# A two-layer graph network on one core: where the first expert network's matmuls run, and where the last layer's attention output is added

## The chip, the cores and the metric

One core of one Trainium2 chip runs the whole program. The metric is the device time of one execution in microseconds (us): 3282.89 is the median of three executions before the change (3281.58 to 3283.08). The engines are TensorE (PE in the profile, with its weight loads as PEld), VectorE (DVE), ScalarE (ACT), GpSimd (POOL), which here issues the indirect gathers, and SyncE (SP), which issues the other transfers.

## The reference, cut to what matters

The input x is 3125 nodes by 256 features, with 50,000 edges. Layer 0 is a block of graph attention (two convolutions), a linear attention and a routed expert network whose gate comes from a third small graph attention over 2048 of the nodes and 32,768 edges. Layer 1 is a graph attention, a linear attention (mix) over normed heads, a batch norm and a second expert network. The part the change touches:

```
# layer 0, expert network: 4 experts, every node through every expert
scores = layernorm(graph_attention(x, W_gat, edges)).mean(heads)   # the gate
w = softmax(top2(scores)); g[e] = w where expert e was chosen, else 0
out = sum_e g[e] * (gelu(x @ W1[e] + b1[e]) @ W2[e] + b2[e])
x = x + out
# layer 1
n = norm(x)
h = n @ W                          # into the graph attention's table
mix = n @ BD, BD built from U^T U of the heads' normed values
x = x + 2 * n + mix                # the additions that move
x = x + batchnorm(graph_attention(h, edges))
```

The kernel pads the nodes to 25 tiles of 128.

## The kernel before, in words

**Graph attention** (`edges` on DVE from L969, `gat` on ACT from L1572 and on PE from L1975, the gathers on POOL at L686). It runs four times, g = 0 to 3. Edges come in batches of 16 slots of 128 edges. POOL issues 16 indirect gathers a batch into one of three row buffers, two batches ahead of the sums. A batch has eight steps; a step multiplies two slots with one-hot matrices and DVE adds the result to the node sums in `arena` (`add_up`, L1091). While batch n is summed, batch n+1 is prepared: its scores are copied (`sE`, from the gathered rows), turned, scanned for maxima (L738), carried over the slots (`chain`), and its weights exponentiated; the last piece of that is `ratio` (L1060). One round of this is a `period` on each engine. g = 2 is the gate's small attention: 18 batches, narrow sums.

**The first expert network** is computed beside g = 2. A unit is one expert on one block of five tiles, so there are 20 units. A unit is eight `up` groups (L1953: two matmuls of 320 columns, the gelu on ACT at L1569, one PSUM bank, 2) and five `down` groups (L1963: four matmuls of 256 columns, bank 3, the bias added on DVE in `y_sum`, L1167). Unit 0's `up` groups run ahead of the loop; then each period of g = 2 does the `up` groups of unit n+1 and the `down` groups of unit n (`expert`, L2051). Each matmul in fp32 shows as two records. The result of a unit goes to DRAM (`y_store`, L531), as the gates are not known yet. Behind the attention DVE computes the gates (`finish`, then L1325 to L1364), the last units end, SP reads all units back in five loads (`y_load`, L536) and DVE multiplies each with its gate and adds it to X (`y_combine`, L1169 and L1173). `score_weights`, `norm_stats` and `norm` follow, and `merged` (L1932) turns the normed tiles and multiplies them with W for g = 3.

**The last layer's mix.** DVE centers and squares the heads of the normed x (L1384 to L1388), scales them (U, L1401), scales X (L1403); PE forms U's context product (L2142); DVE builds `BD` (L1416 to L1420); PE multiplies 25 tiles (`mix1o`, L2192) and DVE adds them to X (L1423). Only then are the sums cleared (L991) and the first batch's steps of g = 3 taken. Its third row buffer overlaps `XT3`, the turned tiles that the mix reads, so POOL's third gather waits for all of the mix.

Each engine follows its own written order and the engines wait for one another by semaphores; `hid_free` counts gelus, `y_out` sums of `down` groups, `bank_free` emptied banks.

```
def expert(n, ups=(), downs=()):
    if g == 2:
        for k in downs:
            down(n, k)
        for m in ups:
            up(n + 1, m)
```

## Time and profile before

| | us |
|---|---|
| median of 3 executions | 3282.89 |
| the profiled execution, device time | 3277.55 |
| its span, first to last instruction | 3275.7 |
| PE busy | 2229.8 (68%) |
| DVE busy | 1937.8 (59%) |
| POOL busy | 1621.1 (49%) |
| ACT busy | 932.4 (28%) |
| mean granted TensorE clock | 0.808 |

Busy time is the union of an engine's instructions. The granted clock is a share of 2.4 GHz: 1.00 is 2.4 GHz, 0.50 is 1.2 GHz, and the mean over a stretch says how long each of the two held. In the timeline a row is start, duration, engine, line, operation, output<-input, shape and count; in brackets the engine's idle time just before it, and what ended that. Of POOL only the handling of a gather shows as busy (0.95 us), with 0.30 us to the next as "issue".

### The profile page before, as it was taken

To read this page: it belongs to the slowest core of one execution; us is meant where nothing else is said; L and a number is where in the kernel's file an instruction comes from. 1 tells how busy PE (TensorE), PEld (TensorE's weight loads), DVE (VectorE), ACT (ScalarE), POOL (GpSimd) and SP (SyncE) were. 2 spreads that over 40 slices of the span, in tenths; PEclk is the share of its full clock that TensorE was granted. 3 is DMA by queue.
4 is the path that set the end of the run, shared out by engine and by line. 5 is a ranking of instruction groups with operands and counts; after the bars stand their busy time and mean duration, and the time that the engine had idled before them with its cause. 6 is when DMAs were issued, how large, how long until landed. Compare 5 with 4: busy or idle time off the path is not lost.

```text
span 3275.7 us, 43279 instructions
## 1 busy us (share of the span) xinstructions
PE 2229.8 (68%) x11313; PEld 1646.5 (50%) x11314; DVE 1937.8 (59%) x5173; ACT 932.4 (28%) x2434; POOL 1621.1 (49%) x1674
## 2 busy tenths in 40 slices
PE   2786377677774777777579999972567777774343
PEld 1364255455553555555457777752445555553333
DVE  6645477777773545445724444439767777778533
ACT  0330122212223555555424444421122222210122
POOL 0003377777706777777055666300557777740033
PEclk8897588878877888888659999986777888886567
DMA  3212344444414444444032222114334444420245
GB/s 112 82 43 63 81 128 131 129 127 131 129 32 144 132 132 132 133 131 125 6 93 52 65 54 52 37 57 162 112 99 130 132 132 131 131 71 0 53 135 162
DMA packets 175390, 326.23 MB, mean 100 GB/s; under 512 B 36838, under 2 KB 116889, under 8 KB 175027
## 3 DMA queue, kind: packets, MB, share of 16 engines
q0 software_dynamic: 75360, 188.47, 21.7%
q1 hardware_dynamic: 99924, 136.46, 13.4%
q8 instruction: 53, 0.87, 0.1%
q14 instruction: 53, 0.43, 0.0%
HBM read 279.26 MB, written 45.54 MB: 99 GB/s over the span
## 4 chain that ended last, share of the span: by engine, by line
PE 43%; DVE 24%; issue 11%; POOL 10%; DMA 5%; ACT 4%; DVEq 2%; SPq 1%; POOLq 0%; ACTq 0%
PE PS L2047 17%; POOL arena L686 9%; PE PS L1959 6%; PE PS L1971 6%; DVE arena L1070 4%; PE PS L1862 3%; PE PS L1928 3%; DMA arena<-tab,idx 2%; DVE arena L1091 2%; DVE MA L738 1%; PE PS L1949 1%; DVE keys L761 1%; DVE X L1173 1%; DVE MX L738 1%; PE PS L2142 1%
## 5 line engine op out<-in xcount | busy, mean ns | idle before, releaser
L686 POOL DMA_INDIRECT arena<-tab,idx x1608 | 1559.0, 970 | 1347.0 <-issue 769.0
L2047 PE MATMUL PS<-arena,oneh 128*128 128x272 f32 (+1 forms) x3216 | 986.5, 465 | 165.5 <-DVE arena L1070 82.7
L2047 PEld LDWEIGHTS PS<-arena,oneh 128*128 128x128 f32 x3216 | 700.0, 237 | 394.2 <-DVE arena L1070 122.8
L1091 DVE TENSOR_TENSOR arena<-arena,PS 128x272 f32 (+1 forms) x804 | 315.6, 392 | 209.4 <-PE PS L2047 109.9
L1070 DVE TENSOR_TENSOR arena<-arena,PS 128x512 f32<-128x512 f32 (+1 forms) x584 | 296.6, 560 | 34.1 <-DVE MX L738 8.8
L1552 ACT ACTIVATE oneh<-PS 128x1024 f32<-128x1024 bf16 x204 | 208.8, 1024 | 370.2 <-PE PS L1990 360.2
L1862 PE MATMUL PS<-ident,arena 128*128 128x128 f32 (+2 forms) x447 | 81.4, 331 | 267.7 <-DVEq L735 127.4
L1959 PE MATMUL PS<-arena 128*128 128x320 f32 x640 | 220.9, 470 | 23.7 <-ACT arena L1569 21.8
L738 DVE TENSOR_TENSOR_SCAN MA<-flN,sS 128x128 f32<-128x128 bf16 x102 | 43.4, 426 | 327.2 <-ACT sS L1552 327.2
L1971 PE MATMUL PS<-arena 128*128 128x256 f32 x800 | 201.9, 397 | 10.3 <-ACT arena L1569 7.9
L1862 PEld LDWEIGHTS PS<-ident,arena 128*128 128x128 f32 (+2 forms) x447 | 66.0, 171 | 283.4 <-issue 149.8
L1990 PE MATMUL PS<-identB,onehT 128*128 128x128 bf16 x1632 | 129.1, 224 | 83.7 <-DVE onehT L999 48.1
L1633 ACT ACTIVATE arena<-arena 128x256 f32<-128x256 f32 x440 | 185.8, 495 | 0.0
L1971 PEld LDWEIGHTS PS<-arena 128*128 128x128 f32 x800 | 150.5, 198 | 34.6 <-ACT arena L1569 8.3
L1569 ACT ACTIVATE arena<-PS,b1T 128x320 f32<-128x320 f32 x160 | 84.3, 527 | 265.6 <-PE PS L1959 263.5
L1552 ACT ACTIVATE arena<-PS 128x256 f32<-128x256 f32 (+4 forms) x304 | 101.2, 396 | 192.8 <-PE PS L1862 97.1
L1990 PEld LDWEIGHTS PS<-identB,onehT 128*128 128x128 bf16 x1632 | 102.5, 99 | 105.7 <-issue 89.1
L1959 PEld LDWEIGHTS PS<-arena 128*128 128x128 f32 x640 | 116.6, 199 | 72.1 <-ACT arena L1569 36.2
L1167 DVE TENSOR_TENSOR arena<-PS,arena 128x256 f32<-128x256 f32 x100 | 42.3, 423 | 151.9 <-PE PS L1971 151.5
L1552 ACT ACTIVATE carry<-PS 128x2 f32<-128x2 f32 x102 | 17.6, 172 | 392.7 <-PE PS L2012 392.7
L2005 PE MATMUL PS<-ident,MA 128*1 128x128 f32 x204 | 44.4, 304 | 111.2 <-DVEq L735 111.2
L1862 PE MATMUL PS<-ident,MX 128*128 128x128 f32 x102 | 35.9, 352 | 106.4 <-DVEq L735 106.4
(353 smaller groups left out, 3016.2 us busy)
## 6 DMA issues: line engine op xcount, KB each, us to landing
onehT<-rel_rows_m SPq DMA_DIRECT2D x84, 512.0 KB, 4.0
arena<-tab,idx POOLq DMA_INDIRECT x1608
y_units<-arena SPq DMA_DIRECT2D x20, 640.0 KB, 5.6
arena<-y_units SPq DMA_DIRECT2D x5, 2560.0 KB, 12.7
tab<-arena SPq DMA_DIRECT2D x15, 660.0 KB, 3.4
onehT<-rel_rows_f SPq DMA_DIRECT2D x18, 512.0 KB, 4.4
xs<-arena SPq DMA_DIRECT2D x1, 7168.0 KB, 37.5
arena<-xs SPq DMA_DIRECT2D x14, 512.0 KB, 4.2
```

The costliest lines, as they stand in the source:

```text
L686: pool.indirect_dma_start(out=R[:, j, u, 0:c + 8], out_offset=None, in_=tab[g], in_offset=bass.IndirectOffsetOnAxis(ap=idx[:, j, u:u + 1], ...
L738: return v.tensor_tensor_scan(out_, d0, d1, init, o0, o1)
L1070: tt(r, r, w.unsqueeze(3).to_broadcast((P, 2, H8, c // 8)), ALU.mult).then_inc(S("scaled"), 1)
L1091: tt(a, a, b, ALU.add).then_inc(S("step_done"), 1)
L1552: return act(out_, in_, ACT.Copy)
L1633: ins = act(R[:, j, u, 0:c], R[:, j, u, 0:c], ACT.Copy, scale=R[:, j, u, c:c + 1])
L1862: return pe.transpose(out_, in_, ident[0:k, 0:k])
L1928: ins = mm(bank(kk)[:, 0:n], XT[:, k, t * P:(t + 1) * P], rhs(k), start=(k == 0), stop=(k == 1))
L1959: ins = mm(bank(2)[:, 0:320], W1e[:, e, k, f * P:(f + 1) * P], XT[:, k, b * TOK + hf * 320:b * TOK + (hf + 1) * 320], start=(k == 0), stop ...
L1971: ins = mm(bank(3)[:, 0:C], hh[:, u % 2, f, k * P:(k + 1) * P], W2e[:, u % EXP0, f, :], start=(f == 0), stop=(f == 3))
L1990: ins = pe.transpose(bank(4).bitcast(BF16)[:, u * P:(u + 1) * P], onehT[:, j, (h * G + u) * P:(h * G + u + 1) * P], identB[:, :])
L2047: ins = mm(to, oneh[:, u // G, u % G, :], R[:, j, u, 0:c + 16], start=(u % 2 == 0), stop=(u % 2 == 1))
```

## The change

Of the first expert network, nine units run beside g = 2 in place of nineteen: a period with an even number does the eight `up` groups of unit n/2, one with an odd number the five `down` groups of that unit. No unit runs ahead of the loop. Eleven units (9 to 19) follow behind the attention, the ten from unit 10 on with the gates known: their `down` results take two banks for `up` and three for `down`, and DVE adds each tile, times its gate, to X at once (`y_direct`). The ten units before them (0 to 9) go through DRAM as before, and are added between (`y_add`, one for two direct tiles). The statistics and the norm of the blocks are put between those too. In the last layer, the centerings of the heads come first and the squares second, X is scaled on ACT, the context product is taken block by block as U is scaled, and the mix runs in 14 groups of up to four half-tiles between the steps of the first batch of g = 3. `XT3` is in two halves, of which only the first overlaps the third row buffer.

```diff
+        LOOP, EARLY = 9, 10
+        def up_bank(u, m):
+            return bank(2 if u < LOOP else (2, 4)[m % 2])
+        def down_bank(u, k):
+            return bank(3 if u < LOOP else (3, 0, 1)[(TB * (u - LOOP) + k) % 3])
...
-        XT3 = arena[:, 22304:22304 + 2 * T * P].rearrange("p (k n) -> p k n", k=2)
+        XT3 = [arena[:, o:o + T * P] for o in (22304, 26656)]
...
@@ POOL
                     if g == 3 and j == NB - 1:
-                        pool.wait_ge(S("mix1_added"), 1)
+                        pool.wait_ge(S("bank_full"), BASE["mix1o"][0] - 5 + MIXG)
...
@@ SP, y_load
+                if u < 2:
+                    sp.wait_ge(S("step_done"), steps_before(3) + 4)
                 else:
-                    sp.wait_ge(S("y_used"), b - 2)
+                    sp.wait_ge(S("y_used"), u - 1)
...
@@ DVE
+            def y_add(u):
+                v.wait_ge(S(f"ld_y{u % 2}"), 16 * (u // 2 + 1))
+                t, e = u // EXP0 * TB, u % EXP0
+                L.all([stt(out=X[:, t + k, :], in0=yC[u % 2][:, k, :], scalar=gates[:, t + k, e:e + 1], in1=X[:, t + k, :],
+                           op0=ALU.mult, op1=ALU.add) for k in range(TB)])
                 tell("y_used")
+            def y_direct(u, k):
+                n, t, e = TB * u + k, u // EXP0 * TB + k, u % EXP0
+                y = yD[:, n % 3, :]
+                v.wait_ge(S("y_full"), n + 1)
+                tt(y, down_bank(u, k)[:, 0:C], b2e[e // 2][:, e % 2 * C:(e % 2 + 1) * C], ALU.add).then_inc(S("y_out"), 1)
+                v.wait_ge(S("y_out"), n + 1)
+                L(stt(out=X[:, t, :], in0=y, scalar=gates[:, t, e:e + 1], in1=X[:, t, :], op0=ALU.mult, op1=ALU.add))
...
-            for k in range(TB):
-                y_sum(UNITS - 1, k)
-            for b in range(T // TB):
-                y_combine(b)
-            score_weights(3, *GATS[3])
-            norm_stats()
-            norm(1, XN)
...
+            tiles = [(u, k) for u in range(EARLY, UNITS) for k in range(TB)]
+            last = len(tiles) - TB
+            for n, (u, k) in enumerate(tiles):
+                y_direct(u, k)
+                if n % 2 and n // 2 < EARLY:
+                    y_add(n // 2)
+                if n == last - 8:
+                    x_stats(*range(T // TB - 1))
+                if n == last - 4:
+                    score_weights(3, *GATS[3])
+                if n == last - 1:
+                    x_rstd(1, slice(0, T - TB))
+                if last <= n < last + 3:
+                    norm_block(n - last, XN)
+            x_stats(T // TB - 1)
+            norm_block(T // TB - 2, XN)
+            x_rstd(2, slice(T - TB, T))
+            norm_block(T // TB - 1, XN)
...
+            def mix_add(i):
+                a, q = i // MIXG, i % MIXG
+                w = slice(4 * q, min(4 * q + 4, T))
+                x = X[:, w, a * P:(a + 1) * P]
+                if not i:
+                    v.wait_ge(S("hstd_ready"), 2)
+                v.wait_ge(S("bank_full"), BASE["mix1o"][0] + i - 4)
+                tt(x, x, bank(i % 4)[:, 0:(w.stop - w.start) * P].rearrange("p (t c) -> p t c", c=P), ALU.add
+                   ).then_inc(S("bank_free"), 1)
...
@@ DVE, edges
                 onehots(0, 0)
                 onehots(0, 1)
+                if lead:
+                    lead()
+                    clear()
                 targets(0)
+                beside(0, 1, 2)
                 row_max(0)
+                beside(3, 4, 5)
                 chain(0)
                 edge_logits(0)
+                beside(6, 7, 8)
                 edge_max(0)
+                beside(9, 10, 11)
                 logits(0, 0)
+                beside(12, 13)
                 ratio(0)
...
@@ ACT
+                for t in range(T):
+                    ins = act(X[:, t, :], X[:, t, :], ACT.Identity, scale=rowsum[:, t:t + 1], bias=rowsum[:, 32 + t:33 + t])
...
@@ PE
                     if g == 2:
-                        for k in downs:
-                            down(n, k)
-                        for m in ups:
-                            up(n + 1, m)
+                        for k in downs if n % 2 else ():
+                            down(n // 2, k)
+                        for m in ups if n % 2 == 0 else ():
+                            up(n // 2, m)
...
+            pe.wait_ge(S("oneh_copied"), 2 * batches_before(3))
+            pe.wait_ge(S("step_done"), steps_before(3) + 4)
+            for m in range(8):
+                up(LOOP, m)
+            for u in range(LOOP, UNITS - 1):
+                up(u + 1, 0)
+                for k in range(4):
+                    down(u, k)
+                    up(u + 1, 2 * k + 1)
+                    if k < 3:
+                        up(u + 1, 2 * k + 2)
+                down(u, 4)
             for k in range(TB):
                 down(UNITS - 1, k)
+            pe.wait_ge(S("y_out"), TB * UNITS)
             merged(3, nodes(R4), 11, "norm_block", C + 16)
```

The order of the program's instructions shows the moves at two places. First TensorE in a period of the third attention (g = 2), from the turn of the scores on. Before, L1959 is `up`, L1971 `down`, L2047 a pair of steps:

```order
L1862 MATMUL PS<-ident,sE 128x128
L1971 MATMUL PS<-arena 128x256 x4
L2005 MATMUL PS<-ident,MA 1x128
L2006 MATMUL PS<-ident,MB 1x128
L1959 MATMUL PS<-arena 128x320 x2
L2047 MATMUL PS<-arena,oneh 128x32 x4
L1971 MATMUL PS<-arena 128x256 x4
L1959 MATMUL PS<-arena 128x320 x2
L2012 MATMUL PS<-ones,carries 128x1 x2
L1990 MATMUL PS<-identB,onehT 128x128 x8
L1959 MATMUL PS<-arena 128x320 x2
L1862 MATMUL PS<-ident,MX 128x128
```

The same stretch of a period with an odd number in the changed kernel, where L2065 is `down`, L2146 the steps, L1956 a turn, L2104 and L2105 the row ends, L2111 the carries and L2089 the one-hots' turn:

```order
L1956 MATMUL PS<-ident,sE 128x128
L2065 MATMUL PS<-arena 128x256 x4
L2104 MATMUL PS<-ident,MA 1x128
L2105 MATMUL PS<-ident,MB 1x128
L2146 MATMUL PS<-arena,oneh 128x32 x4
L2065 MATMUL PS<-arena 128x256 x4
L2111 MATMUL PS<-ones,carries 128x1 x2
L2089 MATMUL PS<-identB,onehT 128x128 x8
L1956 MATMUL PS<-ident,MX 128x128
```

The `up` groups are gone from it; in a period with an even number they stand at the same places and the `down` groups are gone.

Second, TensorE from the context product to the first batch's scale in the last layer. Before, the mix (L2192) stands in one piece ahead of the attention:

```order
L2142 MATMUL PS<-arena 128x129 x50
L2186 MATMUL PS<-MA,ones 128x128
L2186 MATMUL PS<-MB,ones 128x128
L2192 MATMUL PS<-BD,arena 128x128 x50
L1990 MATMUL PS<-identB,onehT 128x128 x16
L346 TENSOR_LOAD steps_m
```

In the changed kernel, behind the targets' product, its 50 matmuls (L2311) stand between the turn of the scores (sE), the row ends (L2104, L2105), the carries (L2111), the turn of the maxima (MX) and the scale (L2136):

```order
L2311 MATMUL PS<-BD,arena 128x128 x12
L1956 MATMUL PS<-ident,sE 128x128
L2311 MATMUL PS<-BD,arena 128x128 x12
L2104 MATMUL PS<-ident,MA 1x128
L2105 MATMUL PS<-ident,MB 1x128
L2311 MATMUL PS<-BD,arena 128x128 x9
L2111 MATMUL PS<-ones,carries 128x1 x2
L2311 MATMUL PS<-BD,arena 128x128 x12
L1956 MATMUL PS<-ident,MX 128x128
L2311 MATMUL PS<-BD,arena 128x128 x5
L2136 MATMUL PS<-rho,oneh 128x8
```

DVE's additions to X stand between the same steps, three or two at a time.

## Rows read from the trace of the kernel before

**Rows 1.** Busy time, calls, clock, DMA share by stretch: second loop, ahead, third loop
```profile
1029.20:1578.10 548.90, 397.03 (x2039) 284.45 (x2040) 274.26 (x808) 278.88 (x726) 400.07 (x415) 0.84 0.45 127
1653.50:1673.60 20.10, 12.52 (x49) 7.38 (x49) 2.70 (x5) 5.09 (x7) 15.42 (x16) 0.50 0.88 301
1697.40:2128.70 431.30, 423.15 (x2496) 333.30 (x2497) 183.72 (x728) 180.21 (x369) 240.77 (x254) 0.99 0.22 51
```

**Rows 2.** Line L1060, once a batch: second layer's loop, then the third's
```profile
L1060 DVE SCALAR_TENSOR_TENSOR rho<-rho,seams x28: 145/147/173, 1029.2 to 1578.1; 1x8 f32<-1x8 f32 x28
...
L1060 DVE SCALAR_TENSOR_TENSOR rho<-rho,arena x18: 145/148/153, 1697.4 to 2128.7; 1x8 f32<-1x8 f32 x18
```

**Rows 3.** Timeline ahead of the third loop
```profile
1653.61 0.94 POOL L686 DMA_INDIRECT arena<-tab,idx  x1 [96.28 <-ACT idx L1552]
...
1668.59 2.50 PE L1959 MATMUL PS<-arena 128*128 128x320 f32 x4 [0.62 <-ACT arena L1569]
...
1672.85 0.94 POOL L686 DMA_INDIRECT arena<-tab,idx  x1 [0.30 <-issue]
...
1687.75 0.40 ACT L1552 ACTIVATE sE<-arena 128x128 f32<-128x128 f32 x1
```

**Rows 4.** Timeline, second layer: the first batch's last gather and the copy of its scores
```profile
1018.07 0.95 POOL L686 DMA_INDIRECT arena<-tab,idx  x1 [0.30 <-issue]
...
1019.68 0.42 ACT L1552 ACTIVATE sE<-arena 128x128 f32<-128x128 f32 x1 [0.93 <-DMA arena<-tab,idx]
```

**Rows 5.** Timeline, third loop: the first gather of a batch
```profile
1825.69 0.94 POOL L686 DMA_INDIRECT arena<-tab,idx  x1 [5.64 <-ACT idx L1552]
```

**Rows 6.** Timeline from the last sum of the third attention to the last units
```profile
2152.82 0.19 DVE L1091 TENSOR_TENSOR arena<-arena,PS 128x32 f32 x1 [0.20 <-DVE arena L1091]
...
2162.72 1.34 PE L1959 MATMUL PS<-arena 128*128 128x320 f32 x4 [1.59 <-ACT arena L1569]
...
2163.90 1.89 PE L1971 MATMUL PS<-arena 128*128 128x256 f32 x8
...
2165.62 1.24 PE L1959 MATMUL PS<-arena 128*128 128x320 f32 x4
...
2177.02 2.50 PE L1959 MATMUL PS<-arena 128*128 128x320 f32 x4 [5.39 <-ACT arena L1569]
...
2193.16 3.78 PE L1971 MATMUL PS<-arena 128*128 128x256 f32 x8 [7.90 <-ACT arena L1569]
```

**Rows 7.** Timeline: the first of the additions back, and the merged pass's start
```profile
2211.19 8.37 DVE L1173 SCALAR_TENSOR_TENSOR X<-arena,gates,X 128x256 f32<-128x256 f32 x20
...
2274.28 3.90 PE L1862 MATMUL PS<-ident,arena 128*128 128x128 f32 x20 [63.47 <-DVEq L735]
```

**Rows 8.** Groups by line, 2153 to 2386 us (busy, mean ns | idle), then line L1070
```profile
L1173 DVE SCALAR_TENSOR_TENSOR X<-arena,gates,X 128x256 f32<-128x256 f32 x100 | 41.4, 480 | 4.2 <-DMA arena<-y_units 3.2
...
L924 DVE TENSOR_SCALAR arena<-X,mv,rstd 128x256 f32<-128x256 f32 x25 | 8.5, 409 | 0.6 <-DVE arena L924 0.6
...
L1167 DVE TENSOR_TENSOR arena<-PS,arena 128x256 f32<-128x256 f32 x11 | 4.7, 425 | 32.8 <-PE PS L1971 32.5
...
L1070 DVE TENSOR_TENSOR arena<-arena,PS x584: 177/680/690, 384.2 to 2943.9; 128x512 f32<-128x512 f32 x147, 128x32 f32<-128x32 f32 x48
```

**Rows 9.** Timeline of the last layer, from U's scaling to the first rescale
```profile
2317.45 0.94 POOL L686 DMA_INDIRECT arena<-tab,idx  x1 [216.02 <-ACT idx L1552]
...
2318.39 8.05 DVE L1401 TENSOR_TENSOR arena<-arena,zz 128x1280 f32<-128x1280 f32 x5
...
2326.55 14.63 PE L2142 MATMUL PS<-arena 128*128 128x129 f32 x100 [22.17 <-DVEq L735]
...
2346.73 14.18 PE L2192 MATMUL PS<-BD,arena 128*128 128x128 f32 x100 [3.73 <-DVEq L735]
...
2363.08 5.72 DVE L991 MEMSET arena<- 128x6800 f32 x1 [1.59 <-issue]
...
2386.54 0.42 DVE L1080 SCALAR_TENSOR_TENSOR arena<-PS,arena 128x256 f32 x1 [0.30 <-issue]
```

More of the change, by code:

```diff
@@ L923, in norm @@
                 for b in range(T // TB):
-                    L.all([ts(dst[:, t, :], X[:, t, :], mv[:, t, 0:1], rstd[:, t:t + 1], ALU.subtract, ALU.mult)
-                           for t in range(b * TB, (b + 1) * TB)])
-                    tell("norm_block")
+                    norm_block(b, dst)
                 tell("xn_ready")
@@ L1317, in _ @@
             edges(2, *GATS[2])
-            def two_sums():
-                y_sum(UNITS - 2, 0)
-                y_sum(UNITS - 2, 1)
-            finish(2, *GATS[2], between=two_sums)
+            finish(2, *GATS[2])
             O16 = Av(16)[:, :, 0:16]
@@ L1402, in _ @@
                 tell("u_ready")
-            L.all([ts(X[:, t, :], X[:, t, :], twice[:, t:t + 1], shift[:, t:t + 1], ALU.mult, ALU.add) for t in range(T)])
             v.wait_ge(S("ld_mix1"), 16 * 6)
@@ L1677, in gat @@
                 one_hots(0, 1)
-                if g == 2:
-                    for m in range(8):
-                        gelu(0, m)
                 break_rows(0)
@@ L1695, in gat @@
                 scale(es.batches - 1, (es.batches - 1) % NB, range(es.last))
-                gelu_of(es.batches - 1, *range(8))
-                gelu_of(es.batches, 0)
+                if g == 2:
+                    for m in range(5):
+                        gelu(LOOP, m)
                 s.wait_ge(S("fin_z"), g + 1)
@@ L1800, in _ @@
             gat(2, *GATS[2])
-            for m in range(1, 5):
-                gelu(UNITS - 1, m)
+            for m in range(5, 8):
+                gelu(LOOP, m)
+            for m in range(2):
+                gelu(LOOP + 1, m)
             s.wait_ge(S("rvar_ready"), 1)
@@ L1805, in _ @@
             tell("rstd_ready")
-            gelu(UNITS - 1, 5)
-            gelu(UNITS - 1, 6)
+            for m in range(2, 7):
+                gelu(LOOP + 1, m)
             s.wait_ge(S("gate_z"), 1)
@@ L1979, in gat, with beside @@
                 base, k = BASE[LAST_PASS[g]]
-                pe.wait_ge(S("bank_free"), base + k)
+                def beside(*groups):
+                    if mixed:
+                        for i in groups:
+                            mixed(i)
+                pe.wait_ge(S("bank_free"), base if mixed else base + k)
                 dcols = dS[:, :, :, :].rearrange("p t k h -> p (t k h)")
@@ L2135, in _, with context @@
             turn_keys(12)
-            def context(rhs, lhs):
-                for a in range(2):
-                    for t in range(T):
+            def context(rhs, lhs, blocks=None):
+                for t in range(T):
+                    if blocks and t % TB == 0:
+                        pe.wait_ge(S(blocks), t // TB + 1)
+                    for a in range(2):
                         kk = P if t < T - 1 else TAIL
@@ L2178, in _ @@
             for k in range(TB):
                 down(UNITS - 1, k)
+            pe.wait_ge(S("y_out"), TB * UNITS)
             merged(3, nodes(R4), 11, "norm_block", C + 16)
-            pe.wait_ge(S("u_ready"), T // TB)
-            context(lambda a, t, kk: U1[0:kk, t, a, :], lambda a, t, kk: U1[0:kk, t, a, 0:P])
-            pe.wait_ge(S("diag_ready"), 1)
-            for a, diag in enumerate((MA, MB)):
-                ins = mm(bank(a)[:, 0:P], ones[:, :], diag[:, :], start=True, stop=True)
@@ L2187, in _, with mix_rows @@
-            ins.then_inc(S("u_rows_ps"), 1)
-            pe.wait_ge(S("ctx_ready"), 2)
-            def mix1o(t, kk):
-                for a in range(2):
-                    ins = mm(bank(kk)[:, a * P:(a + 1) * P], XT3[:, a, t * P:(t + 1) * P], BD[:, a, 0:P],
+            context(lambda a, t, kk: U1[0:kk, t, a, :], lambda a, t, kk: U1[0:kk, t, a, 0:P], "u_ready")
+            def mix_rows():
+                pe.wait_ge(S("diag_ready"), 1)
+                for a, diag in enumerate((MA, MB)):
+                    ins = mm(bank(a)[:, 0:P], ones[:, :], diag[:, :], start=True, stop=True)
+                ins.then_inc(S("u_rows_ps"), 1)
+                pe.wait_ge(S("ctx_ready"), 2)
@@ L2193, in mix1o, with mix_group @@
+            def mix_group(i):
+                a, q = i // MIXG, i % MIXG
+                if i > 3:
+                    pe.wait_ge(S("bank_free"), BASE["mix1o"][0] + i - 3)
+                for t in range(4 * q, min(4 * q + 4, T)):
+                    ins = mm(bank(i % 4)[:, t % 4 * P:(t % 4 + 1) * P], XT3[a][:, t * P:(t + 1) * P], BD[:, a, 0:P],
                              start=True, stop=True)
-                return ins
-            fill(pe, "mix1o", mix1o)
-            gat(3, *GATS[3])
+                ins.then_inc(S("bank_full"), 1)
```

222 lines of the change are left out of this document (128 added, 94 removed).

## The prediction

> **What bounds the kernel now.** I read the busy table by stretches first, then the starts of the line that ends each batch's preparation (the scale of the carried sums, L1060), then the stretches between in order of time. In the third layer's loop (eighteen batches) TensorE is busy 423 of 431.3 us at the full granted clock, 2.4 GHz [rows 1]; nothing else comes near. The second layer's loop, with the same gathers and no expert work, has TensorE at 72%, a mean granted clock of 0.84, and POOL at 400 of 549 us of issuing [rows 1]; POOL's 16 gathers of a batch go out one per 1.25 us (0.95 and 0.30 of issue), 20.0 us, and a batch takes 548.9/27 = 20.33 us. The expert loop takes 431.3/17 = 25.37 us a batch [rows 2], and POOL sits idle 5.6 us in each [rows 5]. So TensorE bounds this loop, and POOL would from 20 us down.
>
> Ahead of the loop, the eight up groups of unit 0 run alone at half clock, 1.2 GHz [rows 1], 3.12 us each (2.50 of TensorE and the wait for the gelu that frees the one PSUM bank). The first batch's gathers end at 1673.8 us, yet its scores are copied (sE) at 1687.75 [rows 3]. In the second layer that copy starts 0.66 us after the last gather's end (1018.07 + 0.95 to 1019.68) [rows 4].
>
> Behind the loop the gates are computed, the last two units finish, all twenty are read back and added on DVE, and only then the norm and the last layer's merged pass start, at 2274.28 [rows 6, 7].
>
> **The change, term by term** (against the profiled execution: 3277.55 us, span 3275.7).
>
> Nothing is taken from the expert work: still twenty units of eight up groups and five down groups. What moves is where they run.
>
> *Price of a unit at full clock.* Up to down starts 1.18 us apart, down to up 1.72 [rows 6]. Eight times 1.18 and five times 1.72 make 18.0 us. A batch's other TensorE work in the loop is then at most 25.37 - 18.0 = 7.4 us.
>
> *Ahead of the loop:* the eight up groups go. The copy of scores can start at 1673.8 + 0.7 = 1674.5: 13.2 us gained.
>
> *Seventeen batches:* half a unit each, 9.0 us, plus 7.4 gives 16.4 us for TensorE, below POOL's 20.0. The period is unseen in this trace: at best 20.0 (sixteen gathers), at worst 25.37 (nothing gained). I take 20.5, near the second layer's 20.33, where the same POOL stream binds; a little more, since batches with ups share one bank. 17 x (25.37 - 20.5) = 82.8 us gained.
>
> *Last batch:* from the last L1060 (2128.7) to the last sum (2152.8 + 0.2) [rows 2, 6] 24.3 us; its eight up groups leave, 9.4 us gained. Steps end at 2153.0 - 13.2 - 82.8 - 9.4 = 2047.6.
>
> *Eleven units behind:* 11 x 18.0 = 198.0 us of TensorE, at full clock, since it had that at 98% busy for 431 us [rows 1]. One us to start. Stalls: ScalarE changes its table for the softmax, the variance's root and the gates' exponential while gelus queue behind. The same waits now show at 2177.02 (5.4 us) and 2193.16 (7.9 us) [rows 6]; two banks for ups and three for downs let two groups pass each. I take 2.7 us, with 0 and 5.4 + 7.9 = 13.3 as ends. The order of steps covers DVE up to the last unit: a tile costs 0.42 + 0.48 and about 0.2 of waits, 1.1 us [rows 8], against 3.6 us of TensorE; a stored unit adds 5 x 0.48 = 2.4 us per two tiles. In the last unit downs come every 1.72 us, and DVE has 1.1 us for each and, behind three of them, a norm block (5 x 8.5/25 us and a wait of 0.15: 1.85 us) [rows 8]: it ends 3.7 us late. The merged pass starts at 2047.6 + 1 + 198.0 + 2.7 + 3.7 = 2253.0 instead of 2274.28: **21.3 us gained**. The 45 us of reading and adding back [rows 7, 8] and the statistics of four of five blocks have gone under TensorE. So of the 105 us won before the gates, 84 are paid back behind them.
>
> *From the merged pass to the first batch of the last layer.* The scaling of U (L1401) starts 44.1 us behind the merged pass [rows 7, 9]. I leave that: ScalarE now copies each transposed tile in two halves, which costs it up to 3 us beside TensorE's products, and DVE does the five centerings first and two of the five squares behind the score split, the same work in another order. The context product ran behind the whole scaling, from 2326.55; now it starts behind the first of five blocks, 2318.39 + 1.6 = 2320.0, and needs its 14.63 us: 2334.6. The mix weights take 5.5 us as before (2341.2 to 2346.73): 2340.1. The memsets follow at once, 5.72 us and three small ones of under 1 us together, 6.7 us: 2346.8. Then come the first batch's steps, which took 16.8 us to the first rescale at 2386.54, 1.4 of it the onehots that now lie ahead: 15.4 us, mostly waits from engine to engine. Between them go the 14 mix groups of TensorE and 14 wider additions on DVE, twelve of 0.68 us and two of 0.3, 8.8 us [rows 8], where 25 additions and their products had 16.3 us for themselves (2346.73 to 2363.08). All of them in the gaps gives 15.4, none 24.2; I take 19.5, about half hidden, since each step's DVE work waits behind the additions put ahead of it. First rescale at 2366.3: **20.2 us gained** relative to the merged pass, with 15.5 and 24.3 as ends. Scaling X leaves DVE (8.2 us) for ScalarE, some 10 us where that engine has nothing to do until the first onehots: nothing on the path.
>
> *Waits that are new.* TensorE starts unit 9 only when all steps are added up: nothing but experts is queued behind. It starts the merged pass only when the last tile's sum is out (the 3.7 us above). ScalarE waits for the last block's variance between two copy blocks of the merged pass: 2.3 us of statistics against 3 us of copies, nothing. POOL's third gather waits for seven mix groups instead of 25 tiles, so it starts near 2355 instead of 2362.3 and lands some 10 us before the second batch needs it.
>
> *Moved queues.* SP: twenty stores and five big loads become ten stores and ten loads; the loads' waits stand ahead of the last layer's weights, but end at the twentieth of fifty tiles, over 70 us before those are used. Cost 0; without that cover the late weights would hold score_weights.
>
> Sum: 21.3 + 20.2 = 41 us, so 3236.5 us for the profiled execution. The median of the runs shown, 3282.89, lies 5.3 us above it: **3242 us**.
>
> **Clock, the weighed rule.** The thinned loop idles where this one never does. In the second layer's loop such idling goes with a mean clock of 0.84, in the stretch ahead of this loop, TensorE busy 62%, with 0.50 [rows 1]. A page of the Trainium skill, "TensorE: Matmul & The Clock Gate", section "Loop structure matters more than you think", says matmuls that wait for a DMA between bursts run cold. By that rule this loop would lose its full clock; by the row of the second layer it keeps most of it, and POOL stays the bound.
>
> **Rivals.**
> - *Partly cold loop.* At a mean of 0.84, TensorE's 16.4 us become 19.5, and the chain's exposed waits (2 to 3 us in a batch with ups) lift the period to 22: 17 x 1.5 = 25 us lost, **3267**. For: periods of even batches have 9.4 us of ups on one bank. Against: the cold share shrinks as TensorE fills up. Chance 0.15.
> - *The loop goes cold for good: slower.* At half clock an up takes 2.50 and its gelu's wait, 3.12 us [rows 3], a down 3.78 [rows 6]. With ups 8 x 2.5 = 20, with downs 5 x 3.8 = 19, and the other 7.4 us grow to 10: 29 us a batch. 17 x 8.5 = 145 us more than my sum: **3387**. It decides from a period of 20.5 + 41/17 = 22.9 us, where nothing is gained. This is what the page's rule gives if the idle of one batch is enough to keep the next one cold. For: the stretch ahead of the loop, 0.5 with TensorE 62% busy. Against: the second layer's loop keeps 0.84 with less work [rows 1]. Chance 0.05.
> - *The last layer gains nothing:* gathers, not the mix, bind its start. Against: POOL began at 2317.45 [rows 9], so two batches were in by 2357.5, 29 us before the first rescale, and the score split that frees it comes no later now. **3262**, chance 0.1.
> - *All slack used:* period 20.1, no stall behind, units at 17.5: 7 + 3 + 5 us more, **3227**. Chance 0.12.
> - That the change doesn't do what it says has nothing: the order of instructions in the section on the change shows both moves.
>
> My forecast, 3234 to 3252, has 0.58. The range takes it, the best case and the partly cold loop: **3225 to 3270**; outside lie the cold loop and the far ends. What this kernel's runs can tell from no change is about 0.2%, 6.6 us. Faster 0.91: all cases but the cold loop, less some of the partly cold one for periods near 22.9. Same 0.03. Slower 0.06.
>
> **What would show it.** L1060's counterpart every 20 to 21 us in the third loop, POOL idle under 1 us a batch, TensorE near 80% at a clock over 0.85; wrong if the period is above 22. Behind the loop, 198 to 210 us of TensorE at full clock and busy over 95%, a unit per 18 us; wrong if downs wait for DVE. The merged pass starting some 205 us after the last sum. In the last layer, from U's scaling to the first rescale 48 us instead of 68, with TensorE's mix groups ended before the chain does; wrong if the first rescale waits for POOL.

## The result and the profile after

The changed kernel takes 3262.7 us (median of 5 runs, 3258.9 to 3269.6) against 3283.1 for the kernel before (3281.6 to 3289.7): a ratio of 0.994, 95% interval 0.9925 to 0.9957. It is 20 us faster; the forecast was 3242, 41 us faster, so the sign and the range held and half of the gain is missing. The profiled execution took 3261.8 us, its span 3260.0.

Busy time by stretch, profile after (start and end; length; busy time and calls of PE, PEld, DVE, ACT, POOL; granted clock; DMA share; GB/s): the third loop whole, a batch with downs, two batches with ups, the units behind, the last loop.

```profile
1690.50:2061.90 371.40, 310.17 (x1884) 237.87 (x1884) 166.71 (x683) 149.20 (x305) 252.78 (x264) 0.86 0.19 45
1719.10:1738.80 19.70, 18.36 (x125) 15.01 (x125) 10.58 (x43) 7.39 (x20) 14.38 (x15) 1.00 0.17 38
1738.80:1761.40 22.60, 16.05 (x101) 11.56 (x99) 9.19 (x41) 9.76 (x16) 17.02 (x18) 0.85 0.22 63
1781.40:1807.70 26.30, 20.24 (x101) 14.68 (x99) 9.22 (x40) 10.19 (x17) 17.19 (x18) 0.68 0.21 54
2080.30:2272.60 192.30, 189.77 (x791) 149.74 (x789) 101.49 (x262) 56.63 (x99) 0.00 (x0) 1.00 0.16 46
2363.60:2923.40 559.80, 415.84 (x2046) 293.61 (x2047) 402.83 (x1025) 111.64 (x318) 388.72 (x402) 0.82 0.43 122
```

The first row answers to the third of [rows 1]: the loop went from 431.3 to 371.4 us, 21.85 us a batch, not 20.5. The batch starts (L1083, before L1060) lie 28.6, 19.7, 22.6, 20.0, 26.3, 19.5, 24.9, 19.6, 24.7, 19.5, 22.6, 20.0, 21.0, 20.0, 21.1, 20.0, 21.1 us apart. Batches with downs (the even places) take 19.5 to 20.0 at a clock of 1.00 and TensorE over 90% busy. Batches with ups take 21 to 28.6, at 0.55 to 0.85. What a long one looks like shows on TensorE's timeline (start, us, what, idle before and its releaser):

```profile
1784.97 1.34 PE L2053 MATMUL PS<-arena 128*128 128x320 f32 x4
1790.41 0.48 PE L1956 MATMUL PS<-ident,sE 128*128 128x128 f32 x1 [4.09 <-ACT sE L1628]
1792.19 0.58 PE L2104 MATMUL PS<-ident,MA 128*1 128x128 f32 x2 [1.30 <-DVEq L746]
1792.57 0.63 PE L2105 MATMUL PS<-ident,MB 128*1 128x128 f32 x2
1793.13 2.50 PE L2053 MATMUL PS<-arena 128*128 128x320 f32 x4
```

An up takes 1.34 us; then TensorE waits 4.09 us for the turn of the scores, whose copy waits for the gather; the next up takes 2.50, the price at half clock, 1.2 GHz. The third up behind that one takes 1.32 again (at 1804.99). Who waits in the loop (us, times, longest):

```profile
POOL arena L697 <- ACT idx L1628: 21.6, 13, 5.7
ACT sE L1628 <- DMA arena<-tab,idx: 41.9, 9, 7.0
PE PS L1956 <- ACT sE L1628: 31.1, 9, 4.5
```

The last addition of the loop's sums (L1114, which ends at 2079.6), the first up of the units behind, the last down's bias added (L1202), and the merged pass's start:

```profile
2079.40 0.19 DVE L1114 TENSOR_TENSOR arena<-arena,PS 128x32 f32 x1 [0.20 <-DVE arena L1114]
2079.75 4.48 PE L2053 MATMUL PS<-arena 128*128 128x320 f32 x16
2079.95 0.42 DVE L1202 TENSOR_TENSOR arena<-PS,arena 128x256 f32<-128x256 f32 x1 [0.36 <-PE PS L2065]
...
2275.85 4.02 PE L1956 MATMUL PS<-ident,arena 128*128 128x128 f32 x20 [3.15 <-DVE arena L1217]
```

These answer to [rows 6, 7]. Eleven units take 193.0 us, from 2079.75 to the end of the last down at 2272.7; in the windows' fifth row, 192.3 us of them, the clock is full and PE 98.7% busy. In the last layer, the reciprocal ahead of U's scaling, the last memset and the first two waits of the steps behind it stood here before:

```profile
2316.95 1.40 DVE L1398 RECIPROCAL zz<-zz 128x200 f32<-128x200 f32 x1
...
2369.43 0.27 DVE L994 MEMSET carries<- 1x256 f32 x1
...
2374.84 0.56 DVE L1036 TENSOR_REDUCE zd<-PS 128x128 f32<-128x384 f32 x1 [3.68 <-PE PS L2024]
2376.75 0.42 DVE L738 TENSOR_TENSOR_SCAN MA<-flN,sS 128x128 f32<-128x128 bf16 x1 [1.35 <-ACT sS L1552]
```

DVE now shows:

```profile
2318.41 1.40 DVE L1465 RECIPROCAL zz<-zz 128x200 f32<-128x200 f32 x1
...
2342.79 5.72 DVE L1012 MEMSET arena<- 128x6800 f32 x1 [1.69 <-issue]
...
2349.15 0.27 DVE L1015 MEMSET carries<- 1x256 f32 x1
...
2350.05 1.88 DVE L1500 TENSOR_TENSOR X<-X,PS 128x512 f32<-128x512 f32 x3
...
2362.78 0.89 DVE L1500 TENSOR_TENSOR X<-X,PS 128x512 f32<-128x512 f32 x2
2363.58 0.15 DVE L1083 SCALAR_TENSOR_TENSOR rho<-rho,seams 1x8 f32<-1x8 f32 x1
...
2365.10 0.42 DVE L1103 SCALAR_TENSOR_TENSOR arena<-PS,arena 128x256 f32 x1 [0.30 <-issue]
```

From the reciprocal to the first rescale it is 46.7 us, where it was 2386.54 - 2316.95 = 69.6 [rows 9]: 22.9 us gained. The first batch's steps, from the end of the memsets (2349.4, before 2369.7) to the rescale, take 15.7 us with the fourteen additions among them (8.0 us of DVE; 8.8 were taken), where they took 16.8 without any. That alone does not say that the additions are hidden: experiment 8 shows what these steps take without them.

### The profile page after: what moved, and what is told of

Read it like the earlier page. It is cut to its first block, busy times and chain, and to the rows that moved or that the text cites. A ratio compares the mean times of both kernels' runs of the same rounds, so it can differ in the third digit from the quotient of the medians.

```text
span 3260.0 us, 43277 instructions
## 1 busy us (share of the span) xinstructions
PE 2241.1 (69%) x11313; PEld 1661.5 (51%) x11314; DVE 1933.9 (59%) x5138; ACT 948.9 (29%) x2484; POOL 1627.2 (50%) x1674
## 3 DMA queue, kind: packets, MB, share of 16 engines
q0 software_dynamic: 75360, 188.47, 21.5%
## 4 chain that ended last, share of the span: by engine, by line
PE 39%; DVE 23%; POOL 13%; issue 12%; DMA 5%; ACT 4%; DVEq 2%; SPq 1%; POOLq 0%; ACTq 0%
PE PS L2146 15%; POOL arena L697 12%; PE PS L2053 5%; PE PS L2065 4%; DVE arena L1093 4%; DMA arena<-tab,idx 3%; PE PS L1956 3%; PE PS L2022 3%; DVE arena L1114 2%; DVE MA L749 1%; PE PS L2043 1%; DVE MX L749 1%; DVE MB L749 1%; PE PS L2250 1%; SPq L444 1%
## 5 line engine op out<-in xcount | busy, mean ns | idle before, releaser
L2146 PE MATMUL PS<-arena,oneh 128*128 128x272 f32 (+1 forms) x3216 | 990.3, 465 | 173.3 <-DVE arena L1093 82.9
L2146 PEld LDWEIGHTS PS<-arena,oneh 128*128 128x128 f32 x3216 | 701.5, 240 | 407.7 <-DVE arena L1093 122.9
L1114 DVE TENSOR_TENSOR arena<-arena,PS 128x272 f32 (+1 forms) x804 | 315.5, 392 | 219.3 <-PE PS L2146 111.1
L1956 PE MATMUL PS<-ident,arena 128*128 128x128 f32 (+2 forms) x447 | 83.9, 340 | 206.4 <-DVEq L746 62.7
L2065 PE MATMUL PS<-arena 128*128 128x256 f32 x800 | 190.7, 382 | 0.9 <-DVE arena L1202 0.6
L2089 PE MATMUL PS<-identB,onehT 128*128 128x128 bf16 x1632 | 129.9, 224 | 76.3 <-DVE onehT L1022 48.4
L1956 PEld LDWEIGHTS PS<-ident,arena 128*128 128x128 f32 (+2 forms) x447 | 69.8, 178 | 220.9 <-issue 86.3
L1628 ACT ACTIVATE arena<-PS 128x256 f32<-128x256 f32 (+5 forms) x329 | 104.1, 372 | 202.0 <-PE PS L1956 109.0
L2065 PEld LDWEIGHTS PS<-arena 128*128 128x128 f32 x800 | 148.7, 190 | 25.0 <-issue 1.0
L2053 PEld LDWEIGHTS PS<-arena 128*128 128x128 f32 x640 | 125.4, 206 | 60.6 <-ACT arena L1645 18.2
L2089 PEld LDWEIGHTS PS<-identB,onehT 128*128 128x128 bf16 x1632 | 103.2, 100 | 97.4 <-issue 76.2
L2104 PE MATMUL PS<-ident,MA 128*1 128x128 f32 x204 | 46.9, 319 | 121.5 <-DVEq L746 121.5
L1628 ACT ACTIVATE sE<-arena 128x128 f32<-128x128 f32 x102 | 42.4, 416 | 252.5 <-DMA arena<-tab,idx 252.3
L1956 PE MATMUL PS<-ident,MX 128*128 128x128 f32 x102 | 36.2, 355 | 111.3 <-DVEq L746 111.3
```

The costliest lines, as they stand in the source:

```text
L1114: tt(a, a, b, ALU.add).then_inc(S("step_done"), 1)
L1628: return act(out_, in_, ACT.Copy)
L1956: return pe.transpose(out_, in_, ident[0:k, 0:k])
L2053: ins = mm(up_bank(u, m)[:, 0:320], W1e[:, e, k, f * P:(f + 1) * P], XT[:, k, b * TOK + hf * 320:b * TOK + (hf + 1) * 320], start=(k == 0) ...
L2065: ins = mm(down_bank(u, k)[:, 0:C], hh[:, u % 2, f, k * P:(k + 1) * P], W2e[:, u % EXP0, f, :], start=(f == 0), stop=(f == 3))
L2089: ins = pe.transpose(bank(4).bitcast(BF16)[:, u * P:(u + 1) * P], onehT[:, j, (h * G + u) * P:(h * G + u + 1) * P], identB[:, :])
```

## The experiments

Twelve runs. Each gives a kernel time beside the kernel before on the same chip (3285.6, 3285.2 and 3282.4 us in the three sets), and a profile, from which the loop's length is read between the first and the last L1083 of the third layer.

**1. Spare products.** The change untouched, with products whose result nobody reads in each batch with ups:

```
 expert(n, ups=(1,))
+spare(n, 2)     # 4 products of an up's shape, into the downs' bank
 if more: s_turn(n + 1)
+spare(n, 1)     # 2 more
```

> The changed kernel takes 3262.7 us; its third loop takes 21.85 us a batch (20.5 forecast), and all of the excess lies in the batches with ups: 28.6, 22.6, 26.3, 24.9, 24.7, 22.6 us, then 21.0, at a granted clock of 0.55 to 0.85, against 19.5 to 20.0 at 1.00 in the batches with downs. Here TensorE gets spare products (the shape of an up, result never read, about 0.6 us each at full clock) in the batches with ups: four ahead of the turn of the scores, where it waited 4.1 us for them in the window read, two behind it. Theory A, the clock: the wait lets the clock fall, and the half clock makes the ups and the chain slow. Then batches with ups take 21 us at a clock over 0.95, the loop 345 to 350 us instead of 371, the kernel 3237 to 3243. Theory B, the gathers: scores come late because POOL issues their gathers late (it waits 21.6 us in the loop for ScalarE's copies of indices, which stand behind the sixth gelu). Then the clock rises, but periods of 24 to 28 us stay in the first half of the loop, and the kernel gains under 8 us (over 3255).

3238.6 us, ratio 0.9863 (0.9848 to 0.9878). The whole loop, and a batch with ups:

```profile
1685.18:2033.44 348.26, 316.06 (x1992) 242.10 (x1992) 167.03 (x683) 150.10 (x305) 253.45 (x264) 0.96 0.21 48
1813.30:1832.50 19.20, 17.51 (x113) 12.79 (x111) 9.17 (x40) 9.71 (x16) 14.63 (x16) 1.00 0.30 71
```

With more work for TensorE the loop is 23 us shorter than in the change's first profile (13 shorter than in its repeat, experiment 4), and 348.3 us is what the forecast had (348.5). No batch takes 24 us or more. The split is not the expected one: batches with ups take 22.6 and 22.7 us at the start and 18.2 to 19.7 from the fifth batch on, not 21, and those with downs 20.0 to 23.4 instead of 19.5 to 20.0. Scores still wait for gathers as long as before (44.6 us in the loop, 41.9 in the change), but TensorE's idle there fell from 31.1 to 11.0 us, the clock stays up, and POOL's wait for the index copies fell from 21.6 to 2.1. Theory A holds against B, and the late index copy, B's cause, goes with the low clock.

**2. The index copy first.**

```
 def period(q, j, more, ahead):        # ScalarE
+    if ahead and g == 2: indices(n + NB, j)
     scale(n, j, (0, 1)) ...
     ...
-    if ahead: indices(n + NB, j)      # behind gelu 5
+    if ahead and g != 2: indices(n + NB, j)
```

> One move: in the third layer ScalarE copies the indices of the batch after next but one at the start of a batch's work, not behind the sixth gelu. Theory B (POOL's gathers start late because of that copy, in batches with ups by up to 5.7 us, and two batches later the scores are late again, in a batch with ups as well): POOL's 21.6 us of waits for the indices go, a part of them turns into waits for the eighth step's sum; the wait of ScalarE for the gathers (41.9 us in the loop) falls below 20, the loop takes 350 to 358 us instead of 371, the kernel 3242 to 3250. Theory A (the half clock alone makes these batches long, the index copy is only late with everything else): POOL then waits for the step's sum as long as it did for the indices, and loop and kernel stay within 5 us (3258 to 3268).

3245.4 us, ratio 0.9877 (0.9862 to 0.9892), loop:

```profile
1688.10:2043.30 355.20, 303.88 (x1884) 234.80 (x1884) 166.99 (x683) 149.14 (x305) 251.62 (x263) 0.89 0.21 47
```

POOL waits for no index any more and 5.9 us for the steps' sums; the scores' wait for gathers fell to 32.6 us, not below 20 as expected. A alone had said that nothing changes, so A alone was wrong too. The margin is thin: the ratio's interval is clear of the change's first one (0.9925 to 0.9957), but of its repeat's (0.9901 to 0.9938) only by 0.0009. Read together, the two experiments say that how late the gathers come and how far the clock falls feed each other. There are still batches of 26.1, 24.9 and 25.0 us at a low clock.

**3. Both.** 

> The spare products (alone: loop 348.2 us, kernel 3238.6) and the early copy of indices (alone: loop 355.2, kernel 3245.4; changed kernel: 371.4 and 3262.7) together. If they cut the same cycle at two places (late gathers make a wait, the wait brings the half clock, the slow batch makes the next gathers late), they don't add up: POOL's 16 gathers of 1.25 us bound a batch at 20.0 us, so the loop takes 342 to 347 us and the kernel 3233 to 3238. If they are two costs of their own, 24 and 17 us, they give 3222, which takes a period of 19.4, below POOL's.

3235.6 us (0.9856, 0.9832 to 0.9881), loop 347.6 at a clock of 0.97, just above the 342 to 347 expected. The two gains don't add, as one cycle cut at two places would have it. The run doesn't prove the cycle: sixteen gathers of 1.25 us hold a batch at 20.0 us, 340 for the loop, so after the spare products' 348.3 there were at most 8 us left to gain for any reason.

**4. The change again.** 

> The changed kernel once more, nothing edited. Its third loop took 371.4 us when first profiled, and the same code took 381.6 us in the run with the mix ahead, while the parts that the change leaves alone differ by up to 5 us a stage between profiles. The median should be 3259 to 3268, the loop 365 to 385 us, with batches of ups at 21 to 29 us. A loop at 350 us would say that the long batches were one execution's accident.

3252.5 us (3242.0 to 3264.5), ratio 0.9920 (0.9901 to 0.9938). The loop, a usual batch with ups, and a long one:

```profile
1684.53:2045.56 361.03, 303.22 (x1884) 233.17 (x1884) 166.60 (x683) 149.41 (x305) 252.88 (x264) 0.88 0.19 46
...
1857.10:1878.00 20.90, 16.21 (x101) 11.73 (x99) 9.18 (x41) 9.80 (x16) 16.02 (x17) 0.84 0.26 67
...
1898.00:1926.20 28.20, 22.91 (x103) 16.80 (x102) 9.27 (x40) 11.12 (x21) 17.93 (x19) 0.61 0.22 51
```

A kernel faster than the 3259 to 3268 expected and a loop of 361.0, shorter than the 365 to 385 expected. In the usual batch TensorE waits 2.65 us for the scores, one up takes 2.50 us behind it, and the next is back at 1.32. In the long one:

```profile
1906.78 0.48 PE L1956 MATMUL PS<-ident,sE 128*128 128x128 f32 x1 [3.90 <-ACT sE L1628]
...
1909.50 2.50 PE L2053 MATMUL PS<-arena 128*128 128x320 f32 x4
...
1921.56 2.48 PE L2053 MATMUL PS<-arena 128*128 128x320 f32 x4
```

A wait longer by 1.25 us, and the ups stay at 2.5 us to the end of the batch, which takes 28.2 us instead of 20.9. A part of that comes back: the next three batches take 19.6, 16.4 and 21.5, so the four together take 85.7 us where two usual pairs take 81.8. Nor does the length of the wait alone decide: behind the 4.09 us of the first profile the ups were back at 1.32 us before the batch's end, and it took 26.3. The batch ahead of it holds the one uneven step of POOL there, 1.86 us of issue instead of 0.30:

```profile
1880.21 0.94 POOL L697 DMA_INDIRECT arena<-tab,idx  x1 [0.95 <-ACT idx L1628]
1883.02 0.94 POOL L697 DMA_INDIRECT arena<-tab,idx  x1 [1.86 <-issue]
```

That it sets off the long batch fits in time, but no run isolates it. Batches of 24 us or more: four in the first profile (28.6, 26.3, 24.9, 24.7), two in this one (28.4, 28.2), and six in that of experiment 8 (28.5, 26.4, 25.3, 24.4, 28.7, 27.5), whose third loop is the same code and took 381.6 us. So the loop of the change varies from 361 to 382 us between executions, and here most pairs of batches without a long one take 41 us, just the 20.5 a batch of the forecast.

**5. Spare products in the first batch only.** 

> The spare products of the first experiment in the loop's first batch only. If the start decides (a first batch of 28.6 us at half clock makes POOL's first gathers late, and every long batch follows from it), the loop falls as with spare products everywhere, to 350 to 356 us, and the kernel to 3240 to 3247. If each batch with ups loses its clock in its own wait for the scores, only the first batch gets shorter (28.6 to 22.6): loop 362 to 372, kernel 3254 to 3262.

3256.0 us, ratio 0.9921 (0.9908 to 0.9934), the change's own within the intervals. The first batch fell to 22.6 us as with spare products everywhere, yet batches of 26.5 and 28.4 us came later, loop 368.1. The start doesn't decide: the eight later batches with ups are at a clock of 0.62 to 0.85 again.

**6. Ups and downs spread evenly.** Four ups in every batch, three or two downs (a table takes the place of `n // 2`), then the same with four spare products in every batch.

> Nine units' ups in the loop as in the change, but four up groups in every batch and two or three down groups beside them (eight units' downs; those of the ninth follow behind the loop, 5 x 1.72 = 8.6 us). No batch has all eight ups with their gelus and none has all downs. Both theories of the long batches say that they go: A, since TensorE is no longer left idle in one batch of two; B, since the index copy stands behind three gelus, not six. Period 20.2 to 20.5 us, the loop 343 to 349 us instead of 371, last batch 4 us shorter, 8.6 us more behind: kernel 3236 to 3246. If an uneven share is not the cause (a loop with a third of its TensorE time idle is cold in any case), the period stays at 21.5 to 22, and the kernel takes 3262 to 3272.

3266.7 us (0.9948, 0.9935 to 0.9962), loop 362.1. Both theories missed; the kernel is in the range of "an uneven share is not the cause".

> The even spread of nine units (loop 362.1 us at a clock of 0.83, kernel 3266.7) with four spare products of an up's shape ahead of every batch's turn of the scores. If the half clock held that loop at 21.3 us a batch, the clock rises over 0.93 and the loop takes 343 to 349 us, kernel 3249 to 3255. If the order of its groups against the chain held it (ups and downs queued ahead of the chain's products in every batch), it stays at 3263 to 3270 or grows by the products' 2.4 us a batch.

3269.0 us (0.9953, 0.9933 to 0.9974), in the range of its second reading (the order of the groups, not the clock, holds it):

```profile
1686.28:2047.20 360.92, 322.19 (x1988) 248.86 (x1989) 166.66 (x681) 147.37 (x303) 252.39 (x264) 0.93 0.21 45
```

An even share does not keep the clock (0.83 for the loop, five of its batches at 0.50 to 0.73). With spare products it is 0.93 and the period still 21.2, so a higher clock does not by itself shorten a loop: the last nine periods (1863.3 to 2047.2) take 20.4 us each, the first eight 22.1. What holds those is not settled.

**7. Twelve units in the loop.** 

> The same spread with twelve units' ups and eleven units' downs in the loop (five or six ups and three or four downs a batch), thirteen stored, seven added directly. TensorE's work of a batch is 12.0 + 7.4 = 19.4 us at full clock, just below POOL's 20.0; behind the loop 8 units and 5 downs are left, 8 x 17.4 + 8.6 = 148 us instead of 191. If the period is POOL's (20.5 to 21), loop 349 to 357 us: kernel 3262.7 - 43 - 17 = 3200, range 3194 to 3210. If the chain of waits from engine to engine counts on top of TensorE's queue once it is 95% full, the period is 22.5 to 23: 3225 to 3240, still below the change.

3230.6 us (3213.4 to 3236.4; ratio 0.9827, 0.9806 to 0.9848), 32 us below the change and 22 below its repeat, loop 363.4 at 0.92, 21.4 us a batch, between the two periods expected (20.5 to 21 and 22.5 to 23). From its last L1083 to the last layer's first it is 269.3 us instead of 301.7, so 32 of the 43 us expected there were gained. Then with the index copy first and spare products in three batches:

> The even spread of twelve units (loop 363.4 us, its first batch 25.8 and the next three 21.5 on average, kernel 3230.6 with runs from 3213 to 3236) with the early copy of indices, and four spare products in each of the first three batches only. If only the start is cold and then POOL's gathers bound it, as its clock of 1.00 in most later batches says: loop 345 to 352 us, kernel 3207 to 3218. If TensorE's queue bounds the later batches (19.4 us of products for 20.0), indices and spare products give the start's 5 us alone: 3222 to 3230.

3216.4 us (0.9792, 0.9769 to 0.9815), as expected, but with a loop of 358.4 at 0.95, above the 345 to 352 of that theory. Then in another order, eight ups and no downs in one batch, four ups and five downs in the next one or two (fewer ups near the end), with the index copy first and spare products in two batches:

> Twelve units in the loop again, but in another order: batches of eight ups and no downs (9.4 us) in turn with one or two of four ups and five downs (13.3 us), early indices, spare products in the first two batches. The first batch now has eight ups instead of five, and the total is that of the run with twelve before (3216.4; loop 358.4). If lateness passes from batch to batch through three buffers of gathers, only the mean counts (19.4 us of TensorE): loop 348 to 356 us, kernel 3206 to 3214. If each batch over 20 us of TensorE adds its excess and a short one does not give it back (16.8, 20.7, 20.7): loop 358 to 366, kernel 3216 to 3226.

3203.2 us (0.9763, 0.9743 to 0.9783), the lowest median of the study, though its interval overlaps with that of the even order ahead of it:

```profile
1688.24:2039.24 351.00, 320.67 (x2064) 251.47 (x2064) 170.99 (x693) 158.94 (x326) 252.42 (x264) 0.99 0.21 51
```

TensorE is 91% busy at 0.99. Periods of 22.3, 20.9 and 18.9 us follow one another, and the loop's mean is 20.6, within the first theory's 348 to 356 us: a batch over 20 us gives its excess back in the next.

> As the run before with thirteen units: one unit more in the loop (1.0 us of TensorE a batch, mean 20.4), 17.4 us less behind it. TensorE and POOL now want the same 20 us a batch. If the loop grows by less than a unit costs behind (loop up by 8 to 12 us), the kernel gains 5 to 9 us on the run with twelve: 3200 to 3208. If TensorE's queue is the bound already, the loop grows by 17 or more and nothing is gained: within 3 us of twelve, or slower.

3206.4 us (0.9772, 0.9757 to 0.9786). This kernel takes the statistics of the fourth block ahead of the additions of its last two stored units, so that block's norm leaves those additions out; the same instructions run in another order, and the time is taken as if they stood in the right one. The loop grew by 11.5 us to 362.5 (its last two periods, of four ups and five downs and of eight and five, took 23.6 and 24.4), as expected, but the stretch behind it lost only 9.5 us of the 17.4 expected. The thirteenth unit gains nothing: the two kernels are the same within their intervals.

**8. The mix ahead.** All fourteen groups ahead of the memsets:

```
 lead()
+beside(*range(14))
 clear()
 ...
-beside(0, 1, 2) ... beside(12, 13)    # between the chain's steps
```

> One part undone: the same fourteen mix groups and wide additions, but all of them ahead of the memsets and of the first batch's steps of the last layer, none between the steps. In the changed kernel 20.8 us lie between the first memset (2342.8) and the first batch's carried scale (2363.6), 6.7 of them memsets, so the steps took 14.1 us with the fourteen additions (8.8 us of DVE) among them. If the steps' waits hide the additions wholly, as that says, then taken out of them they cost their own chain: 8.8 us and the first product, 9 to 13 us later, kernel 3272 to 3276. If the order bought nothing (fewer and wider additions and the later memsets were the whole gain), the steps get shorter by as much as stands ahead: 3260 to 3265.

3276.5 us, ratio 0.9969 (0.9956 to 0.9983). DVE's rows:

```profile
2322.80 1.40 DVE L1461 RECIPROCAL zz<-zz 128x200 f32<-128x200 f32 x1
...
2345.42 0.29 DVE L1484 SCALAR_TENSOR_TENSOR BD<-BD,mask 128x128 f32<-128x128 f32 x1
2348.01 0.69 DVE L1496 TENSOR_TENSOR X<-X,PS 128x512 f32<-128x512 f32 x1 [2.30 <-PE PS L2303]
...
2360.78 5.72 DVE L1012 MEMSET arena<- 128x6800 f32 x1 [1.37 <-issue]
...
2367.13 0.27 DVE L1015 MEMSET carries<- 1x256 f32 x1
...
2377.86 0.42 DVE L1103 SCALAR_TENSOR_TENSOR arena<-PS,arena 128x256 f32 x1
```

From the reciprocal to the rescale 55.1 us, against 46.7 in the change and 69.6 before. So of the 22.9 us gained there, 8.4 come from the additions' place between the steps, just under the 9 to 13 expected, and 14.5 from the rest.

The 8.4 us are not the additions hidden whole, as the expectation had it. Without additions the steps take 10.5 us (2367.4 to 2377.86), with them 15.7, so 5.2 of their 8.0 us of DVE lie on the chain and 2.8 in its gaps. What the place saves is the stretch ahead of the memsets: from the end of BD to the first memset it is 15.1 us here, with TensorE's products and the waits for them, and 1.7 in the change, where the products run beside the memsets. 13.4 less 5.2, and 0.2 of spread, is the 8.4.

The 14.5 us can be read from the profiles by stretch, this run against the kernel before: 6.8 up to the end of BD (X scaled on ScalarE, the context behind the first block), 1.4 for fewer and wider additions, and 6.4 in the steps, which take 10.5 us instead of 16.8 (the onehots, and the waits of 3.68 and 1.35 us for the targets' product and the scores, lie ahead now). The kernel lost 13.7 us on the change's first median; its loop, which the edit doesn't touch, was 10 us longer in the profile.

## Why the prediction was right or wrong

It had the sign, the range and both places of the gain, and missed one term by more than all the others; half of the forecast gain did not come.

- **Ahead of the loop (-13.2): right.** The first L1083 stands at 1690.5, 6.3 us behind the forecast's 1684.2, but the unchanged work ahead of it is 5.6 us later as well (the first gather starts at 1659.21, before at 1653.61 [rows 3]); that is spread between executions, since in the repeat L1083 stands at 1684.5.
- **Seventeen batches (-82.8): the step that failed.** Measured -59.9 in the first profile, -70.3 in the repeat. "I take 20.5" was the period that POOL sets, and batch pairs at 41 us as well as the 348.3 us with spare products bear it out. Left out was what the idle itself does: in a loop bound by gathers TensorE waits for scores in the batches with ups (31.1 us in nine waits, up to 4.5), the clock falls to its lower level, the rest of the batch takes longer, and the next index copy and gathers start late. The rival "partly cold loop" (period 22, 25 us lost, chance 0.15) had the first half of this: its period was right (21.85), its clock nearly (0.84 forecast, 0.86 measured). Neither it nor the sum had the second half, ScalarE's index copy behind the sixth gelu, for which POOL waits 21.6 us: moved ahead by itself it took the loop to 355.2 (experiment 2). The view that gave it too little weight was a mean: TensorE's 16.4 us of 20 looked well filled, but that is a batch of ups with idle in one piece and a batch of downs with none. The signs named for the loop were means too, and all but the period held (TensorE 84% busy at 0.86). The other rival, cold for good, did not come: in each batch with downs of this profile the clock is at 1.00.
- **The weighed rule.** The trace shows 0.55 to 0.85 in batches in which TensorE waits long for gathered scores, 1.00 in those in which it doesn't, and 0.96 for the loop once products fill the wait. The Trainium skill, "TensorE: Matmul & The Clock Gate", section "Loop structure matters more than you think", says that a long wait for a DMA between matmuls makes TensorE go cold. The trace agrees for the batches with ups (0.55 to 0.85), not for the loop as a whole (0.86).
- **Last batch (-9.4): too much by 2.8.** From its L1083 (2061.9) to the last sum (2079.6) it took 17.7 us, not 14.9. Which of its downs and waits fill the difference, no run shows.
- **Eleven units (205.4 from the last sum to the merged pass): 9.1 us better.** 2275.85 - 2079.6 is 196.3. TensorE waits 2.5 us for gelus (2.7 taken), so a unit is (193.0 - 2.5)/11 = 17.3 us instead of 18.0, 7.5 us in all; the start takes 0.2 us, not 1; and from the last down to the merged pass it is 3.2 us (3.7 taken).
- **Last layer (-20.2): measured -22.9, and near in part by luck.** The first memset comes 22.9 us behind the start of U's scaling (21.7 forecast). The steps with the additions took 15.7 us, not 19.5, but not because more of the additions hides: 5.2 us of them are exposed where 4.1 were taken, and the steps alone took 10.5 us, not the 15.4 carried over from the kernel before, since their first waits had gone with the onehots (experiment 8).
- **Nothing else on the path: right.** The last loop takes 559.8 us against 554.2, but 554 to 560 in all the profiles of the same code (20.5 to 20.7 us a batch), so this is spread.

For the profiled execution: 41.5 forecast (21.3 + 20.2, rounded to 41 there), less 6.3 (ahead of the loop, 5.6 of it spread), 22.9 (loop) and 2.8 (last batch), plus 9.1 (units) and 2.8 (last layer), less 5.7 from the first rescale to the end, in unchanged code, is 15.7; measured 3277.6 - 3261.8 = 15.8.

## What to carry to other kernels

When work is taken off TensorE until another engine bounds the loop, read the batches one by one: where its new idle lies and what the clock does behind it, since a mean over two kinds of batches hides both. Here filling that idle with work that is there anyway paid most (twelve units, 3203 us in an uneven order and 3216 in an even one, both with the index copy first and a few spare products), then spare products alone (3239 us); an even spread of too little work did neither (3267 us). Additions of 0.6 us each, up to three at a time between the steps of a chain of waits, are not free: two thirds of their time lengthened the chain. They paid because the products and waits ahead of them went beside other work. And a chain's time taken over from the old kernel has to be read wait by wait: which of its waits does the change itself remove?

## What was not expected of the hardware

- Products whose result is thrown away made the kernel faster, 3238.6 us against 3262.7 and 3252.5 in the change's two sets: 108 more recorded TensorE calls in the loop, 31.1 us of waits down to 11.0, granted clock 0.86 to 0.96. Ahead of the even spread of nine units they raised the clock as well (0.83 to 0.93) and gained nothing.
- A wait of 2.65 us was followed by one up at half clock (2.50 us) and the next at 1.32; a wait of 3.90 us by ups at 2.5 us for the rest of the batch. 1.25 us more of waiting went with a batch longer by 7.3 us (28.2 against 20.9), of which 3.9 were left after the next three batches.
- Executions of one code differ in this loop by 20 us (361.0, 371.4, 381.6 us in three profiles). The changed kernel's eleven timed runs lie between 3242.0 and 3269.6 us, the kernel before's 38 beside the experiments between 3277.7 and 3293.1.
